# A two-layer graph kernel: the row term c stored as a 257th column of v, two banks for v, three tiles transposed by TensorE, a new order at the head, the last tile in halves

## What was changed

c leaves ScalarE as column 257 of v's hi part and VectorE as the same column of the lo part; c_rows adds the two columns once for 14 tiles and once for two. The v product of tile t uses ps_t[1] or ps_s[2] by turns and waits for the lo part of tile t-2. The first three tiles of adj are turned whole by TensorE in four groups through the four ps_s banks, without row splits and without DMA transposes. At the head the loads, the masks, x's lo parts (two of the four on GpSimd) and the weight work come in a new order, and in each step of layer 1 VectorE makes xt_lo ahead of x1. The last tile of layer 2 goes through exp, hi, lo and the transposes in two halves, each with a semaphore of its own. Cut to its core (rows(n) shifts the counts of the row splits by two, since three tiles have none):

```diff
+    FIRST = 3
+    VW = D + 2
...
-        v_split = sb("v_split", [P, NT, 2 * D], F16)
+        v_split = sb("v_split", [P, NT, 2 * VW], F16)
+        c_sum = sb("c_sum", [P, NT])
...
-            return ps_o[1] if t == NT - 1 else ps_t[1]
+            return ps_o[1] if t == NT - 1 else (ps_t[1], ps_s[2])[t % 2]
+
+        def rows(n):
+
+            return n + (1 - FIRST)
...
+                if RING <= n < RING + FIRST:
+                    sp.wait_ge(first_trans_done, (n - RING + 1) * NG)
+                elif n >= RING:
+                    sp.wait_ge(row_lo_done, rows(n - RING))
+                    sp.wait_ge(last_lo_done, rows(n - RING))
...
+            def turn_last_prob(h):
+
+                hs, js = slice(h * HALF, (h + 1) * HALF), slice(h * NT // 2, (h + 1) * NT // 2)
+                sp.wait_ge(row_hi_part_done, h + 1)
+                sp.dma_start_transpose(t_hi[1][:, js, :], row_hi[1][:, hs]).then_inc(turned_hi_part[h], 16)
+                sp.wait_ge(row_lo_part_done, h + 1)
+                sp.dma_start_transpose(t_lo[1][:, js, :], row_lo[1][:, hs]).then_inc(turned_lo_part[h], 16)
...
-            for g in range(NG):
-                load_x(g)
-            load_adj1(2)
+            load_x(0)
+            load_x(1)
             sp.dma_start(bq_s[:, :], bq).then_inc(w_loaded, 16)
             for name, src in ((wq_s, wq), (wk_s, wk)):
                 sp.dma_start(name[:, :, :], src.rearrange("(k p) d -> p k d", p=P)).then_inc(w_loaded, 16)
             sp.dma_start(bk_s[:, :], bk).then_inc(w_loaded, 16)
+            load_adj1(2)
+            load_x(2)
+            load_x(3)
             load_adj1(3)
-            turn_inc_hi(0)
-            turn_inc_lo(0)
+            load_adj1(4)
             sp.dma_start(wv_s[:, :, :], wv_t.rearrange("(k p) d -> p k d", p=P)).then_inc(wv_loaded, 16)
             sp.dma_start(bv_s[:, :], bv).then_inc(wv_loaded, 16)
-            load_adj1(4)
-            turn_inc_hi(1)
-            for s in range(1, NT):
+            load_adj1(5)
+            load_adj1(6)
+            turn_inc_hi(FIRST)
...
+            sp.wait_ge(prod_done, 2 * NT - 2)
+            for h in range(2):
+                turn_last_prob(h)
...
+            def x_lo_part(g):
+                ts = slice(g * XT, (g + 1) * XT)
+                pool.wait_ge(x_hi_done, g + 1)
+                nc.gpsimd.tensor_tensor(x_split[:, ts, D:2 * D], xs[:, ts, :], x_split[:, ts, 0:D],
+                                        ALU.subtract).then_inc(x_lo_done[g], 1)
...
+            x_lo_part(1)
+            head_norm(2)
+            x_lo_part(3)
+            head_norm(3)
             pool.wait_ge(wv_loaded, 16 * 2)
             nc.gpsimd.tensor_scalar(wv_u[:, :, 0:D], wv_s[:, :, :], W_SCALE, None, ALU.mult).then_inc(wv_u_done, 1)
-            layer1_step(1)
+            row_rstd(0)
+            head_norm(4)
+            head_norm(5)
+            row_rstd(1)
             pool.wait_ge(wv_hi_done, 1)
             nc.gpsimd.tensor_tensor(wv_lo[:, :, :], wv_u[:, :, :], wv_hi[:, :, :],
                                     ALU.subtract).then_inc(wv_lo_done, 1)
-            for s in range(2, NT + 4):
+            keep_x1(0)
+            head_norm(6)
+            for s in range(5, NT + 4):
...
+            def transpose_group(n, g, bank):
+
+                for i in range(LANES):
+                    c = (g * LANES + i) * P
+                    last = nc.tensor.transpose(bank[:, i * P:(i + 1) * P], adj_s[:, n % RING, c:c + P], ident[:, :])
+                return last
+
+            def first_transposes(n):
 
                 pe.wait_ge(inc_done, n + 1)
-                if n >= 2:
-                    pe.wait_ge(last_lo_done, n - 1)
-                for i in range(LANES):
-                    c = ROW + i * P
-                    last = nc.tensor.transpose(ps_s[n % 2][:, i * P:(i + 1) * P], adj_s[:, n % RING, c:c + P],
-                                               ident[:, :])
-                last.then_inc(trans_done, 1)
+                for g in range(NG):
+                    if n > 0:
+                        pe.wait_ge(first_lo_done, (n - 1) * NG + g + 1)
+                    transpose_group(n, g, ps_s[g]).then_inc(first_trans_done, 1)
+
+            def last_transposes(n):
+
+                pe.wait_ge(inc_done, n + 1)
+                if n - 2 < FIRST:
+                    pe.wait_ge(first_lo_done, FIRST * NG)
+                else:
+                    pe.wait_ge(last_lo_done, rows(n - 2))
+                transpose_group(n, LAST, ps_s[n % 2]).then_inc(trans_done, 1)
...
-                    pe.wait_ge(v_lo_done, t)
+                    if t >= 2:
+                        pe.wait_ge(v_lo_done, t - 1)
...
+                    if m >= FIRST:
+                        pe.wait_ge(turned_hi[m % 2], turned_count(m, m % 2))
+                        pe.wait_ge(turned_lo[m % 2], turned_count(m, m % 2))
                     if m >= 2:
                         pe.wait_ge(z_done, m - 1)
-                if g == LAST:
-                    pe.wait_ge(last_lo_done, m + 1)
-                product_group(m % 2, m % TURNS, g, x_split)
+                if m == 0:
+                    pe.wait_ge(x_lo_done[g], 1)
+                if m < FIRST:
+                    pe.wait_ge(first_lo_done, m * NG + g + 1)
+                elif g == LAST:
+                    pe.wait_ge(last_lo_done, rows(m))
+                product_group(m % 2, m % TURNS, g, x_split, D)
 
             pe.wait_ge(ident_ready, 1)
-            inc_transposes(0)
-            inc_transposes(1)
+            first_transposes(0)
             weight_product()
             weight_biases()
+            first_transposes(1)
             for g in range(NG):
-                pe.wait_ge(x_lo_done, g + 1)
-            for s in range(2, NT + 2):
+                inc_product(0, g)
+            first_transposes(2)
+            for g in range(NG):
+                inc_product(1, g)
+            last_transposes(3)
+            for s in range(4, NT + 2):
                 inc_product(s - 2, 0)
                 if s < NT:
-                    inc_transposes(s)
+                    last_transposes(s)
...
+            prob_product(NT - 2, 0)
+            pe.wait_ge(z_done, 2 * NT - 2)
+            for g in range(NG):
+                if g % 2 == 0:
+                    pe.wait_ge(turned_hi_part[g // 2], 16)
+                    pe.wait_ge(turned_lo_part[g // 2], 16)
+                product_group(1, 1, g, v_split, VW)
...
+            def second_mask_half():
+
+                act.wait_ge(adj_loaded[1], 16)
+                nc.scalar.activation(mask[1][:, HALF:N], adj_s[:, 1, HALF:N], ACT.Sign).then_inc(half_sign_done, 1)
+                act.wait_ge(half_sign_done, 1)
+                nc.scalar.activation(mask[1][:, HALF:N], mask[1][:, HALF:N], ACT.Relu,
+                                     accum_out=count_parts[:, 1, 1:2]).then_inc(half_mask_done, 1)
+
+            def first_hi_tile(n):
+
+                for g in range(NG):
+                    act.wait_ge(first_trans_done, n * NG + g + 1)
+                    nc.scalar.copy(t_hi[n][:, g * LANES:(g + 1) * LANES, :],
+                                   ps_s[g][:, :]).then_inc(first_hi_done, 1)
...
-                nc.scalar.activation(v_split[:, t, 0:D], v[:, 0:D], ACT.Copy, scale=1.0 / (X_SCALE * W_SCALE))
-                nc.scalar.activation(c_row[:, t:t + 1], v[:, D:D + 1], ACT.Identity,
-                                     scale=2 * QK_SCALE / (X_SCALE * W_SCALE),
-                                     bias=c_bias[:, :]).then_inc(v_hi_done, 1)
+                nc.scalar.activation(v_split[:, t, 0:D + 1], v[:, 0:D + 1], ACT.Copy,
+                                     scale=1.0 / (X_SCALE * W_SCALE)).then_inc(v_hi_done, 1)
...
+            second_mask_half()
             x_hi_part(0)
             x_hi_part(1)
-            inc_hi_tile(0)
+            first_hi_tile(0)
             x_hi_part(2)
             x_hi_part(3)
-            mask_tile(2)
-            layer1_step(0)
+            first_hi_tile(1)
+            mask_tile(3)
+            mask_tile(4)
+            first_hi_tile(2)
+            inc_hi_tile(3)
+            mask_tile(5)
+            act.wait_ge(wv_u_done, 1)
+            act.wait_ge(w_bias_done, 2 + KD)
+            nc.scalar.copy(wv_hi[:, :, :], wv_u[:, :, :]).then_inc(wv_hi_done, 1)
             act.wait_ge(g_done, 1)
             for m in range(KD):
                 nc.scalar.activation(g_hi[:, m, :], ps_w[:, m * D:(m + 1) * D], ACT.Copy,
                                      scale=W_SCALE).then_inc(g_hi_done, 1)
-            layer1_step(1)
-            act.wait_ge(wv_u_done, 1)
-            act.wait_ge(w_bias_done, 2 + KD)
-            nc.scalar.copy(wv_hi[:, :, :], wv_u[:, :, :]).then_inc(wv_hi_done, 1)
-            for s in range(2, NT + 2):
+            last_hi_group(3)
+            inc_hi_tile(4)
+            mask_tile(6)
+            last_hi_group(4)
+            xt_hi_tile(0)
+            mask_tile(7)
+            inc_hi_tile(5)
```

(174 more changed lines are left out.)

32 lines of the change are left out of this document (12 added, 20 removed).

## The computation

```python
def _L0_gnn_ref(cur, incidence_m):
    mask = incidence_m > 0
    head = jax.lax.stop_gradient(mask.astype(incidence_m.dtype))
    head = head / jnp.maximum(jnp.sqrt(jnp.sum(head * head, axis=-1, keepdims=True)), EPS)
    inc = incidence_m + head
    return (inc @ cur) / jnp.sum(inc, axis=-1, keepdims=True)

def _L1_gnn_ref(x, spatial_encoding, edge_encoding, Wq, bq, Wk, bk, Wv, bv):
    q = x @ Wq.T + bq
    k = x @ Wk.T + bk
    v = x @ Wv.T + bv
    a = q @ k.T * scale + spatial_encoding + edge_encoding
    return jax.nn.softmax(a, axis=-1) @ v

x = _layernorm(x + _L0_gnn_ref(x, adj), axis=-1)
x = _layernorm(x + _L1_gnn_ref(x, adj, adj, Wq, bq, Wk, bk, Wv, bv), axis=-1)
```

## Where the time went without the edit

| what | value |
|---|---|
| time, median of 3 runs | 349.44 us (348.2 to 350.79) |
| the profiled execution: its own time, its span | 349.22 us, 347.4 us |
| busy share of the span: TensorE, VectorE, ScalarE, GpSimd | 86%, 69%, 52%, 24% |
| mean granted TensorE clock | 0.979 of full speed |
| DMA traffic | 68.33 MB, mean 197 GB/s |

### Profiler output for the unedited kernel

How to read it: one execution, slowest core, us unless ns; L and a number is a source line. 1 busy time by engine, 2 the same in 40 slices (tenths; PEclk the granted TensorE clock), 3 DMA queues, 4 the chain that set the end, 5 groups by cost and what they waited for, 6 DMA issues and landing times.

```text
span 347.4 us, 6437 instructions
## 1 busy us (share of the span) xinstructions
PE 297.7 (86%) x2332; PEld 226.1 (65%) x2332; DVE 240.1 (69%) x516; ACT 181.0 (52%) x226; POOL 83.0 (24%) x92
## 2 busy tenths in 40 slices
PE   0178778788888888999989999999999999999964
PEld 0067667677777777898636666776666776666853
DVE  3959779877777779643656777767866667866631
ACT  1698888777888884232364444442244432244400
POOL 1225357644444443121100000000000000000120
PEclk9996989999999999999999999999999999999988
DMA  7999999999777844670069989999888899885460
GB/s 256 373 298 217 256 271 240 263 229 232 202 200 205 205 84 81 125 255 2 0 173 233 218 200 248 211 255 246 211 216 231 222 186 217 212 223 120 98 139 16
DMA packets 127319, 68.33 MB, mean 197 GB/s; under 512 B 117953, under 2 KB 122945, under 8 KB 123457
## 3 DMA queue, kind: packets, MB, share of 16 engines
q1 hardware_dynamic: 127296, 68.04, 80.6%
HBM read 36.57 MB, written 2.10 MB: 111 GB/s over the span
## 4 chain that ended last, share of the span: by engine, by line
issue 58%; PE 14%; ACT 8%; DMA 7%; DVE 7%; SPq 3%; POOL 2%; POOLq 0%; ACTq 0%; DVEq 0%
PE ps_o L412 9%; DMA adj_s<-in_adj 7%; ACT row_hi L566 4%; PE ps_t L454 3%; PE ps_s L461 2%; POOL rstd L341 2%; ACT mask L554 2%; ACT t_hi L573 2%; DVE row_lo L694 2%; DVE v_split L745 1%; SPq L238 1%; SPq L267 1%; ACT mask L557 1%; DVE adj_s L678 1%; DVE x_split L752 1%
## 5 line engine op out<-in xcount | busy, mean ns | idle before, releaser
L412 PE MATMUL ps_o<-x_split,t_hi 128*128 128x256 f16 x512 | 88.7, 279 | 6.9 <-DVE z L708 4.8
L341 POOL TENSOR_TENSOR rstd<-var_eps,minus_half 128x1 f32<-128x1 f32 x32 | 43.2, 1349 | 206.6 <-DVE var_eps L715 206.6
L412 PE MATMUL ps_o<-v_split,t_hi 128*128 128x256 f16 x512 | 86.3, 276 | 3.1 <-DMA t_lo<-row_lo 3.0
L641 ACT ACTIVATE adj_s<-adj_s,exp_bias 128x2048 f32<-128x2048 f32 x16 | 32.0, 2002 | 86.6 <-DVE exp_bias L834 86.6
L412 PE MATMUL ps_o<-x_split,t_lo 128*128 128x256 f16 x256 | 71.4, 279 | 0.0
L412 PE MATMUL ps_o<-v_split,t_lo 128*128 128x256 f16 x256 | 70.5, 275 | 0.0
L412 PEld LDWEIGHTS ps_o<-x_split,t_hi 128*128 128x128 f16 x512 | 50.5, 100 | 13.5 <-issue 5.1
L412 PEld LDWEIGHTS ps_o<-v_split,t_hi 128*128 128x128 f16 x512 | 50.5, 99 | 12.8 <-issue 3.9
L504 PE MATMUL ps_s<-xt_hi,yt_hi 128*128 128x512 f16 x128 | 48.5, 379 | 1.4 <-DVE chunk_max L822 1.4
L504 PE MATMUL ps_s<-xt_lo,yt_hi 128*128 128x512 f16 x128 | 48.5, 379 | 0.0
L504 PE MATMUL ps_s<-xt_hi,yt_lo 128*128 128x512 f16 x128 | 48.5, 379 | 0.0
(11 more groups left out here) (94 smaller groups left out, 380.8 us busy)
## 6 DMA issues: line engine op xcount, KB each, us to landing
adj_s<-in_adj SPq DMA_DIRECT2D x30, 1024.0 KB, 6.0
adj_s<-in_adj SPq DMA_DIRECT2D x4, 512.0 KB, 5.6
xs<-in_x SPq DMA_DIRECT2D x4, 512.0 KB, 9.3
out<-out_t SPq DMA_DIRECT2D x16, 128.0 KB, 2.7
t_hi<-row_hi SPq DMA_TRANSPOSE x32, 4.3
t_lo<-row_lo SPq DMA_TRANSPOSE x32, 4.3
wq_s<-in_wq SPq DMA_DIRECT2D x1, 256.0 KB, 8.5
wk_s<-in_wk SPq DMA_DIRECT2D x1, 256.0 KB, 8.4
```

Of the source, the lines that this page charges most:

```text
L341: nc.gpsimd.tensor_tensor(rstd[:, :], var_eps[:, :], minus_half[:, :], ALU.pow).then_inc(rstd_done, 1)
L412: last = nc.tensor.matmul(ps_o[p][:, 0:D], left[:, j, :], right[:, j, c:c + D], start=(j == 0 and a == 0), stop=(j == NT - 1 and a == 2))
L641: nc.scalar.activation(prob[b], score, ACT.Exp, scale=2.0, bias=exp_bias[:, :], accum_out=den[:, :]).then_inc(exp_done, 1)
```

## A guess before measuring

The prediction saw no engine full in layer 1's steady part, a ring of waits setting its 9.04 us step. It summed 349.4 - 10 (step) - 4.5 (head) - 3 (end) = 332 us, between 326 and 340.

## Measured

Faster: a run takes 6.5% less time than it did.

The changed kernel takes 326.84 us (324.15 to 328.7, four runs) against 348.88 us: a ratio of 0.9354, 95% interval 0.927 to 0.9439, or 22.0 us less. Of its four runs two had a mean granted clock of 0.993 (324.15 and 325.61 us) and two of 0.974 (328.07 and 328.7 us). The trace is of the fastest run, so the two profiled executions lie further apart: spans of 347.4 and 322.4 us, 25.0 us.

What follows compares the result with a forecast made beforehand.

Steps and rivals of the forecast that it cites:

- The main cause: Layer 1 step: a second bank lets the v product wait for a lo part made a step earlier; 9.04 us becomes 7.8.
- the ring: Layer 1: waits through ScalarE's t_hi, VectorE's t_lo and v_lo, the v product, ScalarE's v and two mask passes set 9.04 us.
- The step that failed: Layer 1: the step falls from 9.04 to 7.8 us, not by both waits in full, since TensorE and DMA come next.
- a need of 8.0 us: Layer 1: DMA work per step, read from a DMA share of 0.89 over six steps of 54.2 us in all.
- The second half of the same step: Layer 1: about eight steps at 9.04 us give 10 us; lead-in and run-out are freer already.
- The c operation: Layer 1, ScalarE: the second bank's opening of the wait cycle also drops most of c's 0.26 us from the step.
- The head: Kernel start: three tiles without DMA transposes relieve the DMA queue, against more PSUM evictions and GpSimd's x parts; gain 4.5 us.
- the 36 further transposes: Kernel start: TensorE's 36 extra transposes fall largely into its idle time; no separate size given.
- other work of GpSimd: Kernel start: GpSimd's x parts stand against the gain, with more PSUM evictions; net gain put at 4.5 us.
- The end: Last tile of layer 2: halves let the product start on the first half; 3 us of the 10.08 between the last sums.
- The rival: Start and layer 1: first product some 15 us later, DMA holds the step near 9 us; about 354 us, slower chance 0.02.
- the term for the step: Layer 1: 10 us of the total gain, from about eight steps falling from 9.04 to 7.8 us.

## Looking back

### Why the prediction was right in its direction and its range, and where a step of it missed

**The main cause, foreseen.** The kernel became 22 us faster (326.8 us after 348.9), and 14 of these come from giving v a second PSUM bank. With one bank the v product of a tile waited for VectorE's lo part of the tile before, which came behind t_lo, behind ScalarE's t_hi, behind two mask passes, behind ScalarE's copies of v and y, and so behind the v product of the tile before: a ring, 9.04 us long, while no engine was full. Two runs show it from both sides. The kernel before with nothing but the second bank took 334.8 us instead of 349.2, its step 7.53 us. The changed kernel with that bank taken back took 340.8 us instead of 326.8, its step 9.04 us, although all else of the change was there. The row that named the ring is TensorE's wait for v_split, 14.9 us in ten waits before and none after.

**The step that failed: the size of the new step.** The forecast put the new step at 7.8 us, because TensorE and the DMA engines would come next, and it read a need of 8.0 us from the DMA share, 0.89 of 9.04 us. The step fell to 7.23 us and the share rose to 1.11; with the second bank alone it was 7.53 us at 1.08. Share times step stays near 8 us in all three (8.0, 8.0, 8.1), so the share is not a load that ends at 1.00, and it did not set the step. The trace of before already held a window, from 30 to 40 us, at 1.13. The Trainium skill, page "Perfetto Trace Analysis", section "Identifying the Most-Contended Engine", says that occupancy misleads for DMA because there are 16 engines, and to go by HBM utilization; the runs here agree as far as the first half goes. What bounds the step now is TensorE, busy for 43.49 us of 43.49 without a wait. Its need too was put a little high, at 7.4 us from 44.3 us of busy matmuls in six steps; six steps of 7.23 us take 43.4 us, so the busy time read in a stretch with waits was 2% too long. The same section of the Trainium skill says that matmul busy share is not a good measure of how close TensorE is to its peak. The traces agree: the same work read 44.3 us before and 43.5 us after.

**The second half of the same step: how many steps gain.** The forecast counted about eight at 9.04 us and wrote off the others. There were seven, which gained 1.79 us each, 12.5 us; the step ahead of them gained 2.7 us more and two behind them 0.9. That makes 16.1 us in the trace, where 10 were forecast.

**The c operation.** The forecast counted c's 0.26 us on ScalarE as part of the ring. It was not: with one bank and without c, the step stayed at 9.04 us, as ScalarE then waited 0.28 us for the y product, which it needs next. c was done in that wait. Only once the bank no longer binds do c's operation and the 0.54 us for which VectorE waited for rstd come into question: the step is 7.53 us with both and mostly 7.23 us without them. With the second bank alone the chain of waits runs in each step through VectorE and GpSimd's rstd, and never through c. In the changed kernel VectorE makes xt_lo ahead of x1 and waits for rstd in none of the six steps. So the traces give the 0.3 us to that wait; no run took one of the two alone.

**The head.** Forecast 4.5 us. With the old head and all else of the change the kernel took 330.8 us, 3.9 us more, and in the traces the first v product comes 4.8 us earlier. From 10 us to the first v product TensorE's idle time fell from 15.35 to 8.54 us, and its busy time rose by 2.0 us, at a mean granted clock of 0.96 after 0.89. So the 36 further transposes did fall largely into idle time, as forecast. Part of the idle time only moved: TensorE waits 3.17 us just ahead of the first v product, behind a chain that holds GpSimd's rstd (2.59 us) and its lo part of the weights (2.48 us). The forecast had set other work of GpSimd against the gain, its lo parts of x; one of these stretched a pass of VectorE by 1.85 us. How much of the gain the transposes by TensorE give, and how much the order of the loads and of the small work, stays open; they were not tried one by one.

**The end.** Forecast 3 us; with the last tile whole the kernel took 330.5 us, 3.6 us more, and the traces show 4.1 us. The forecast named both parts, the wait for the last lo transpose and the lower clock. The wait fell from 3.02 us before to 0.50 us, and the product behind it from 7.20 us, at a mean granted clock of 0.76, to 5.56 us at 1.00: 2.5 us by the wait and 1.6 us by the clock. The run with the last tile whole shows the same: TensorE stood still for 3.47 us, and the last product ran at a mean granted clock of 0.65, for the most part at the lower of the two levels, 1.2 GHz, and took 8.44 us; in halves it stood still for 0.50 us, kept 2.4 GHz and took 5.56 us. The Trainium skill, "TensorE: Matmul & The Clock Gate", section "What's actually happening", describes the throttled state as the default that activity releases; these two traces agree at the end of the kernel. All three traces with the last tile whole show a mean clock of 0.65 to 0.76 over the last product, and all three with halves show 1.00. But standing still does not lower the clock each time: ahead of the first v product TensorE stood still for 3.17 us in the one trace and 3.16 us in the other, and then ran at 1.00 in the one and at 0.60 in the other. So the clock behind the same stretch of standing still can differ between executions, and the clock's share at the end is known only from these few traces.

**The slower side.** The rival was that the head's new order would delay the first product and the DMA engines hold the step near 9 us. The first product started at 22.7 us instead of 27.0, and the step fell even with all tiles turned by DMA.

The parts taken by themselves, 14.4 us for the bank, 3.9 for the head and 3.6 for the end, add up to 21.9 of the 22.0 us. That so little is left is partly luck: the changed kernel's own runs spread over 4.5 us, and the sum leaves nothing for the step that is shorter again than with the bank alone, which gives 2.2 us over twelve steps in the traces (88.41 against 86.24 us). That the time came out 5 us under the 332 us forecast lies mostly in the term for the step: 10 us were forecast, and the two runs on the bank give 14.4 and 13.9 us.

### What to carry to other kernels

Where a step is longer than every engine's work in it, look for a ring of waits: follow the wait that recurs in each step (here TensorE's for the reader of its one PSUM bank). Price the opened ring by the engine with the most work, together with the waits that recur on the next engine, and not by a DMA share, which stood at 1.11 here without setting the step. An operation inside the ring's engine need not lie in the ring: look whether the next thing that engine needs would be there any earlier without it. At the end of a kernel, a transfer in halves can pay twice, as it did here: the wait ahead of the last product is shorter, and the product behind a short wait ran at the full clock.

### What the runs showed of the hardware that was not expected

VectorE's pass that forms inc took 2.34 or 2.35 us almost everywhere, but 4.20 us where it ran beside GpSimd's subtraction for x's lo part, in the head of the changed kernel (timelines of VectorE and GpSimd):

```profile
21.68 4.20 DVE L798 SCALAR_TENSOR_TENSOR adj_s<-mask,head_r,adj_s 128x2048 f32<-128x2048 bf16 x1 [0.77 <-POOL head_r L372]
```

```profile
21.61 2.13 POOL L390 TENSOR_TENSOR x_split<-xs,x_split 128x1024 f16<-128x1024 f32 x1
```

The 1.85 us more are nearly the length of the GpSimd operation, and the traces of the two runs with one bank and with the last tile whole show the same (4.21 and 4.22 us). The same GpSimd operation at 16.05 us took 2.13 us too, and the VectorE work beside it, which reads one of its operands from PSUM, was not stretched visibly (2.46 us for four lo groups, 2.48 us elsewhere). The Trainium skill, "GPSIMD Engine Reference", section "Key points", says that GpSimd shares its SBUF interfaces with VectorE and that VectorE instructions with two SBUF inputs contend; the 4.20 us agree.

The other way round it is GpSimd that takes longer. In the steps of layer 1 its rstd, an operation on one column, starts just behind the same pass of VectorE and takes 2.59 us, against 0.55 us in the last steps, where that pass no longer runs:

```profile
78.28 2.34 DVE L798 SCALAR_TENSOR_TENSOR adj_s<-mask,head_r,adj_s 128x2048 f32<-128x2048 bf16 x1
```

```profile
78.45 2.59 POOL L378 TENSOR_TENSOR rstd<-var_eps,minus_half 128x1 f32<-128x1 f32 x1 [1.26 <-DVE var_eps L843]
...
145.20 0.55 POOL L378 TENSOR_TENSOR rstd<-var_eps,minus_half 128x1 f32<-128x1 f32 x1 [1.37 <-DVE var_eps L843]
```

So whichever of the two started later took longer in these rows. It is this stretched rstd for which VectorE waits in each step with the second bank alone.
